# A graph network's indirect row gathers, with and without a bounds check on their indices

**Trace summary.** The page is one execution under the profiler, slowest core; times in us unless marked ns, Lnnn a source line. Parts: engine busy times, 40 slices in busy tenths (PEclk is TensorE's granted clock), DMA queues, the critical chain, the costliest instruction groups (busy, mean ns, idle before and its releaser), DMA issues. The chain is left out here.

```text
span 4114.2 us, 68060 instructions
## 1 busy us (share of the span) xinstructions
PE 2946.4 (72%) x19190; PEld 2492.5 (61%) x19190; DVE 2397.7 (58%) x8709; ACT 1893.5 (46%) x4552; POOL 2795.9 (68%) x2656
## 2 busy tenths in 40 slices
PE   4600277776777477666665889879887888689997
PEld 1100166665666466666665777767776777477776
DVE  6766488887999634444443223323234777577877
ACT  5857333333555345444444233323233766444444
POOL 5545577756777577777775777677776777575550
PEclk9855599998999788887787999999998999899999
DMA  2279544446888545555554445445455988677774
GB/s 64 66 235 309 174 150 146 153 146 197 277 277 277 166 132 158 156 154 155 158 151 137 139 156 161 159 129 157 155 164 179 287 275 285 193 207 218 214 212 150
DMA packets 444493, 748.78 MB, mean 182 GB/s; under 512 B 74999, under 2 KB 118574, under 8 KB 444146
## 3 DMA queue, kind: packets, MB, share of 16 engines
q1 hardware_dynamic: 302658, 510.60, 38.2%
q0 software_dynamic: 86448, 131.28, 13.5%
q10 hardware_dynamic: 55040, 102.78, 6.6%
HBM read 498.86 MB, written 296.87 MB: 193 GB/s over the span
## 5 line engine op out<-in xcount | busy, mean ns | idle before, releaser
L1992 POOL DMA_INDIRECT t_in_a<-table_b,idx_w x882 | 966.1, 1095 | 368.2 <-issue 360.9
L1992 POOL DMA_INDIRECT t_in_a<-table_a,idx_w x882 | 950.3, 1077 | 306.0 <-issue 273.8
L2017 PE MATMUL wide<-t_in_c,t_in_a 128*128 128x172 f32 x2940 | 559.7, 329 | 323.9 <-DMA t_in_a<-table_b,idx_w 258.5
L2125 ACT ACTIVATE feat<-wide 128x512 f32<-128x512 f32 x490 | 290.6, 593 | 1024.4 <-PE wide L2017 1022.9
L2017 PEld LDWEIGHTS wide<-t_in_c,t_in_a 128*128 128x128 f32 x2940 | 457.5, 199 | 364.1 <-DMA t_in_a<-table_b,idx_w 292.6
L2092 PEld LDWEIGHTS wide<-weights,feat 128*128 128x128 f32 x3920 | 524.2, 199 | 158.5 <-issue 151.9
L2283 DVE TENSOR_TENSOR t_node_y<-wide,bias 128x512 f32<-128x512 f32 x294 | 201.0, 684 | 681.2 <-PE wide L2092 678.5
L2161 ACT ACTIVATE t_node_h<-t_node_y,scale 128x128 f32<-128x128 f32 x1176 | 468.4, 485 | 191.0 <-DVE scale L2334 189.5
L2092 PE MATMUL wide<-weights,feat 128*128 128x128 f32 x3920 | 537.5, 282 | 6.3 <-DVE t_node_y L2289 3.6
L2513 POOL DMA_INDIRECT t_in_a<-table_a,idx_w x294 | 297.1, 1011 | 203.7 <-issue 112.5
L2302 DVE TENSOR_TENSOR t_node_y<-t_node_y,t_in_x 128x1024 f32<-128x1024 f32 x98 | 120.1, 1226 | 482.8 <-ACT t_node_y L2141 480.6
(11 more groups left out here) (325 smaller groups left out, 5592.9 us busy)
## 6 DMA issues: line engine op xcount, KB each, us to landing
t_in_b<-table_a SPq DMA_DIRECT2D x196, 512.0 KB
t_in_b<-table_b SPq DMA_DIRECT2D x147, 512.0 KB
xs<-t_node_y SPq DMA_DIRECT2D x147, 512.0 KB
t_in_x<-xs SPq DMA_DIRECT2D x147, 512.0 KB, 7.4
table_b<-t_node_h ACTq DMA_DIRECT2D x98, 512.0 KB, 4.0
table_a<-t_node_h ACTq DMA_DIRECT2D x98, 512.0 KB, 7.9
t_in_x<-in_x SPq DMA_DIRECT2D x194, 256.0 KB, 6.3
table_a<-t_node_h SPq DMA_DIRECT2D x49, 512.0 KB, 5.9
```

The lines of the kernel that those rows point to most:

```text
L1992: pool.indirect_dma_start(out=got_rows[:, n % DS, h * WIN + j, :], out_offset=None, in_=st.table, in_offset=bass.IndirectOffsetOnAxis(ap=i ...
L2017: last = nc.tensor.matmul(by_g[:, :, p0:p0 + WP], got_rows[:, k, h * WIN + j, :], window[:, n % MR, h * WIN + j, :].rearrange("p (g q) -> ...
L2125: nc.scalar.activation(flat_half(q), sum_bank(q)[:, :], ACT.Copy).then_inc(flat.of(q), 1)
```

**Old kernel.**

| what | us |
|---|---|
| time, median of 3 runs | 4115.51 (4111.75 to 4125.8) |
| time of the profiled execution | 4115.9 |
| its span | 4114.2 |
| TensorE busy | 2946.4 (72%) |
| GpSimd busy | 2795.9 (68%) |
| VectorE busy | 2397.7 (58%) |
| ScalarE busy | 1893.5 (46%) |

**Task.**

```python
# stage 0, twice, with W1 then W2 (dinv = rsqrt(1 + in-degree), norm = dinv[src] * dinv[dst])
xw = x @ W;  out = relu(segment_sum(xw[src] * norm[:, None], dst) + xw * (dinv * dinv)[:, None] + b)
# stage 1
msg = concatenate([nodes[src] @ W1.T, nodes[dst] @ W2.T]); idx = concatenate([dst, src])
out = relu(nodes @ W0.T + segment_sum(msg, idx) / maximum(count(idx), 1))
# stage 2, three layers
S = segment_sum(X[src], dst);  X = relu(((1 + eps[l]) * X + S) @ W1[l] + b1[l]) @ W2[l] + b2[l]
# stage 3
c = concatenate([x[src], x[dst], relation_embedding[edge_type]], axis=1) @ W1 + b1
alpha = softmax of leaky_relu(c @ w2) over the edges of one dst
out = leaky_relu(segment_sum(c * alpha[:, None], dst))
```

**Change tried.** Three gathers lose their bounds check: the forward one (L1992 in the profile), the backward one of the mean stage (L1986) and that of attention (L2513). Places without an edge get an index inside the table in its stead. In the forward list such a place keeps the source number of the edge that follows in the order by destination, which the list holds anyway. In the backward list it gets the number of its place (`part[:, 0:1]` holds 0 to 127 down the partitions). Their rows are now read; the masks have zeros for them as before. One VectorE instruction of the list building goes away, two others change their operands.

```diff
--- before.py
+++ after.py
@@ -868,11 +868,10 @@
                         link(v.tensor_scalar(src_count[:, :], src_count[:, :], float(P), None, ALU.is_gt))
                         link(v.tensor_reduce(over[:, 1:2], src_count[:, :], X, ALU.add))
                         link(v.tensor_tensor(over[:, 0:1], over[:, 0:1], over[:, 1:2], ALU.add))
-                        v.tensor_copy(node_i_[:, :, :], w_[0])
-                        link(v.tensor_scalar(w_[2], w_[1], -FAR, FAR, ALU.mult, ALU.add))
+                        link(v.tensor_copy(node_i_[:, :, :], w_[0]))
                         v.tensor_scalar(part_i[:, :, :], node_i_[:, :, :], 2, None, ALU.arith_shift_right)
                         link(v.tensor_scalar(turn_i[:, :, :], node_i_[:, :, :], HG - 1, None, ALU.bitwise_and))
-                        v.tensor_tensor(w_[3], w_[2], listed[:, :, :, S_], ALU.add)
+                        v.tensor_copy(w_[3], listed[:, :, :, S_])
                         link(v.scalar_tensor_tensor(out=w_[4], in0=turn_i[:, :, :], scalar=float(WP), in1=part_i[:, :, :],
                                                     op0=ALU.mult, op1=ALU.add))
                         link(v.tensor_tensor(w_[5], w_[4], shift_p[:, :, :].to_broadcast([P, WIN, LIST]), ALU.subtract))
@@ -1984,14 +1983,14 @@
                                 for j in range(WIN):
                                     w = (2 * i + h) * WIN + j
                                     pool.indirect_dma_start(out=back_rows[n % DS][:, h * WIN + j, :], out_offset=None,
-                                                            in_=st.table, bounds_check=NP - 1, oob_is_err=False,
+                                                            in_=st.table,
                                                             in_offset=bass.IndirectOffsetOnAxis(ap=idx_s[:, w:w + 1], axis=0))\
                                         .then_inc(back_got.of(q), 16)
                             for j in range(WIN):
                                 w = (2 * i + h) * WIN + j
                                 pool.indirect_dma_start(out=got_rows[:, n % DS, h * WIN + j, :], out_offset=None, in_=st.table,
-                                                        in_offset=bass.IndirectOffsetOnAxis(ap=idx_w[:, w:w + 1], axis=0),
-                                                        bounds_check=NP - 1, oob_is_err=False).then_inc(got.of(q), 16)
+                                                        in_offset=bass.IndirectOffsetOnAxis(ap=idx_w[:, w:w + 1], axis=0))\
+                                    .then_inc(got.of(q), 16)
 
                 @block.tensor
                 def _(pe):
@@ -2248,7 +2247,7 @@
                         empty = feat[5][:, 0:WINDOWS]
                         target = feat[5][:, 512:512 + WINDOWS]
                         hi_, lo_, at_ = (banks[5 + z][:, 0:WINDOWS] for z in range(3))
-                        chain.link(dve, v.tensor_scalar(empty, at_, 0.0, FAR, ALU.is_equal, ALU.mult))
+                        chain.link(dve, v.tensor_scalar(empty, at_, 0.0, part[:, 0:1], ALU.is_equal, ALU.mult))
                         v.tensor_scalar(loc_s[:, :, 0], at_, -1.0, None, ALU.add)
                         chain.link(dve, v.scalar_tensor_tensor(out=target, in0=hi_, scalar=256.0, in1=empty, op0=ALU.mult,
                                                                op1=ALU.add))
@@ -2512,8 +2511,8 @@
                         for j in range(WIN):
                             pool.indirect_dma_start(out=got_rows[:, n % DS, h * WIN + j, :], out_offset=None, in_=table_a,
                                                     in_offset=bass.IndirectOffsetOnAxis(
-                                                        ap=idx_w[:, q * WIN + j:q * WIN + j + 1], axis=0),
-                                                    bounds_check=NP - 1, oob_is_err=False).then_inc(got.of(q), 16)
+                                                        ap=idx_w[:, q * WIN + j:q * WIN + j + 1], axis=0))\
+                                .then_inc(got.of(q), 16)
 
                 @block.tensor
                 def _(pe):
```

**After the run.** Faster: a run takes 1.6% less time than it did.

The changed kernel takes 4056.01 us (4051.52 to 4063.5, 4 runs) beside 4120.23 us (4111.75 to 4125.8, 4 runs) of the kernel before: ratio 0.9843, 95% interval 0.9818 to 0.9868, so 64 us less. The profiled execution's span is 4056.8 us.

What follows compares the result with a forecast made beforehand. The prediction took GpSimd to set the pace outside attention: 2058 x 0.052 = 107 us, less 15 for extra rows, 92, rounded to 88 for latency of fuller gathers, so 4028 us, range 3995 to 4085.

Steps and rivals of the forecast that it cites:

- The main cause: At the forward and mean-stage backward gathers: without the check each falls from 997 to 945 ns, on the pace-setting GpSimd.
- The extra rows: In the second convolution and third layer, 52 MB more fill the DMA engines and halve the 2 x 15 us gain.
- The 4 us taken off for fuller gathers at the ends of passes: At the ends of the passes: latency of fuller gathers, for which the gain of 92 us was rounded to 88.
- Seven sets at GpSimd's pace: All passes outside attention: 2058 gathers paced by GpSimd, each 0.052 us shorter, 107 us in all.
- the longer gathers: Where GpSimd sets the pace: gathers that now and then run long, expected to stay as they are.
- the 8 and the 4: Third layer: half its 15 us gain lost to near-full DMA engines; pass ends: 92 us rounded to 88 for latency.
- Attention: At the 294 gathers of attention: no gain counted, since TensorE is busy for 181 of 200 us.

**Why the prediction was right in its mechanism and generous in its sum.**

The prediction was 4028 us (3995 to 4085); measured were 4056.0 us beside 4120.2 us, ratio 0.9843 (0.9818 to 0.9868): 64 us gained, where 88 were forecast.

- **The main cause, right.** An indirect gather of 128 rows costs GpSimd 997 ns with the bounds check and 944 ns without it, and in the mean stage and the three isomorphism layers GpSimd's row of gathers sets the pace; those stages became 65.8 us shorter, and the others changed little. With the check put back while every index stays valid, the gather took 1000 ns and the kernel 4120.6 us, as before (ratio 1.0002). The price could be read ahead of the change, from unchecked gathers of other rows in the same trace (945 ns).
- **The extra rows, free.** The prediction let the 52 MB of extra rows eat half the gain of the second convolution and of the third layer, 15 us in all, since the DMA engines were busy there for 0.88 and 0.89 of the time. That step was wrong. The third layer gained 12.5 us of its 294 x 0.053 = 15.6 us, with the DMA share at 0.94; with the check back in the convolutions and attention alone it gained 19.2 us. And reading the extra rows with the check in place left the whole time where it was, within 6 us. The 4 us taken off for fuller gathers at the ends of passes don't show either: from the last gather to the next pass the mean stage and the layers took 108 us in sum before and 109 after.
- **Seven sets at GpSimd's pace: the step that failed.** A set is the 294 gathers of one list in one pass. The prediction took all seven sets outside attention, 2058 gathers, as paced by GpSimd, since it started 141 to 146 in every 200 us that were looked at. Two of the sets, the convolutions, are not. With the check back in the convolutions and in attention alone the kernel took 4053.8 us, the same as without any check (0.9846 and 0.9843). In the first convolution, of which the prediction gives no reading, a block takes 9.0 us before and 9.1 after, set by the exchange between VectorE and TensorE that makes the backward list (the mean stage's second list); TensorE never waited for a gather there from 600 us on, and GpSimd's saving turned into waiting for TensorE (13.6 to 44.0 us). When a third of that list work was moved to the next pass, TensorE began to wait for gathers and the change shortened the gathers of this pass from 398.5 to 387.2 us. In the second convolution VectorE was busy for 320 of 330 us, and the pass kept its length (451.0 and 449.5 us) although TensorE's waits for gathers fell from 107.4 to 35.9 us. The row of the profile from which the prediction read the 141 gathers has VectorE at 193.9 of 200 us.
- **Why the first convolution deceives.** GpSimd may run ahead of TensorE by eight halves of a block, four blocks. Before the change it issued the pass's gathers in 411 us, 8.4 us per block, against 9.0 consumed: over 49 blocks it drew ahead by some 30 us, about three blocks, and the pass was over before the limit held it long. An engine that hardly waits (13.6 us) looks like the one that sets the pace.
- **The sum, put right.** The mean stage and the layers hold 588 + 882 = 1470 gathers; 1470 x 0.053 = 78 us. They became 65.8 us shorter in the profiled run of the changed kernel, and 72.5 us shorter in that with the check back in the convolutions and attention. The mean stage gave 32.9 and 34.7 of it, where the estimate is 31; what is missing lies in the layers (32.9 and 37.8 for 47), in gathers that run long. In the changed kernel's trace the 882 gathers of the layers took 89 us more than so many medians (921.5 us, less 882 x 0.944), in that of the kernel before 75 us (954.4 less 882 x 0.997). In the first two layers this part is 46 to 51 us in the three traces with the check there and 53 to 58 in the three without it, so some of it comes with the shorter gather; in the third it lies between 24 and 31 us without such an order. The prediction had left the longer gathers as they were.
- **Luck in the sum.** With the convolutions at nothing the prediction's own terms come to 1470 x 0.052 = 76 us, less 8 for the third layer and 4 for the ends: 65, beside 64 measured. That would have been close by luck, since the 8 and the 4 weren't due as far as the runs show, and the loss in longer gathers, some 14 us (89 less 75), wasn't foreseen. The profiled runs before and after also differ by 8 us in their start, 483.2 and 491.3 us; four other traces, of either kind, have 484 to 488.
- **Attention, right.** It was counted at nothing, since TensorE is busy there for 181 of 200 us, and changed by 1.3 us (559.2 to 557.9).

**What to carry to other kernels.**

To find the engine that sets the pace of a stage, begin with the consumer: where it never waits for the producer's data, a faster producer is paid for nothing, however seldom the producer itself waits. A producer with room to run ahead can issue almost without a pause through a whole short stage. But a consumer that does wait for the data proves nothing by itself: in the second convolution TensorE waited 107 us for gathers, and shorter gathers gave nothing, since VectorE further down was busy for 320 of 330 us. So look for the engine that is full before a gain is counted. An optional check on an indirect transfer is worth taking away where the issuing engine is the limit, even if more bytes move, as long as every index can be made valid cheaply and the DMA engines have room (here with their share at 0.94 or less).

**What the runs showed of the hardware.**

The price of a checked gather depends on the number of indices that it drops by 3 ns at most: 997 ns with a third of the places dropped, 1000 ns with none, beside 944 and 947 ns without the check in different runs. The gap between two gathers stayed at 0.30 us, so their starts moved from 1.30 to 1.25 us apart. Each checked gather also has one MOVE of 29 ns on GpSimd's instruction queue (2352 before, none after); it doesn't lengthen the gap, so the 53 ns lie in the gather itself.

The gathers that run long in the layers begin while VectorE works on one of two instructions: the compare that makes the mask (1.22 us) or, in the third layer, the residual sum (1.23 us). Both have two inputs in SBUF, the on-chip memory in which the gather's indices lie too. Here is one in the layer at 2417 us of the kernel after, GpSimd's row of time and then VectorE's (start, duration):

```profile
2416.00 0.94 POOL L1991 DMA_INDIRECT t_in_a<-table_b,idx_w  x1 [0.30 <-issue]
2417.25 1.75 POOL L1991 DMA_INDIRECT t_in_a<-table_b,idx_w  x1 [0.30 <-issue]
2419.30 0.94 POOL L1991 DMA_INDIRECT t_in_a<-table_b,idx_w  x1 [0.30 <-issue]
```

```profile
2416.95 1.22 DVE L2210 TENSOR_TENSOR t_in_c<-span_w,loc_w 128x1032 f32<-128x1032 f32 x1
```

The compare runs from 2416.95 to 2418.17. The gather that begins within it, at 2417.25, takes 0.81 us longer than its neighbours and ends 0.83 us after the compare by these rounded times, nearly as if it had done its work only then. In the first two layers all 81 gathers that ran over 80 ns long begin within such a compare and end 0.82 us after it; in the kernel before, with the check, there are 83, and they end 0.87 us after it. Such a gather begins 0.30 us after the start of the compare at the median, in the kernel before 0.56 us: the quicker gathers ahead of it bring it there earlier, and it waits longer. The two layers lose 57.8 us in such gathers, 46.1 before: a part of the saving is eaten so. In the third layer 36 of the 43 long gathers begin within the residual sum and end 0.82 us after that. So their number goes by blocks (40, 41 and 43 in the three layers of 49 blocks), not by gathers, and a cheaper gather doesn't take them away.

The next VectorE instruction that gathers often meet there doesn't do this: 36 gathers of the three layers begin under the sum with the bias (L2282, 0.69 us, one input in SBUF and one in PSUM, TensorE's output memory) with 0.25 us or more of it to go, and none takes over 0.95 us. The Trainium skill's page "SBUF — State Buffer", section "Who interferes with whom", says that a VectorE instruction with two SBUF inputs contends with a GpSimd instruction that reads SBUF; the trace agrees, if the gather counts as such a reader, with 0.81 us lost in this instance. No run here took the compare or the residual sum away, so that they cause the stretch is read from this coincidence in time.
